# Transposed routed products, deeper store rings and paired first key products in a transformer block kernel

## What was changed

Five things are done. The products for gate and up of a routed tile exchange their operands: the weights become the stationary side, 32 products with 128 columns in place of 8 with 512, and their result is the transposed one, so that the transposes `turn_mid`, their bank and the copy `mrt` go. `yr` has 4 buffers in place of 2, `sh` has 8 in place of 3. The first group's GELUs wait for the stores of `yr` only at the four output tiles that share its memory. The second half of the first-layer weights is loaded from tile 73 on in place of tile 76. At the start, `x` tile 1 is loaded ahead of all key weights, tile 2's statistics come after the copies of the weights, and the key products of tiles 0 and 1 run chunk by chunk as the weights arrive.

```diff
+LAST_GU = [j for j in range(RT) if SHARED.index(("gu", NG - 1, 7)) in range(*units_of(j))][0]
...
     M = at(36, 4); yr = [M.alloc(f"yr{i}", [128, D], BF16) for i in range(2)]
+    M = at(152, 4); yr += [M.alloc(f"yr{i}", [128, D], BF16) for i in range(2, 4)]
...
-    sh = [M.alloc(f"sh{i}", [128, 512], BF16) for i in range(3)]
-    mrt = [M.alloc(f"mrt{i}", [128, 256], BF16) for i in range(2)]
+    M = at(168, 4); sh = [M.alloc(f"sh{i}", [128, 512], BF16) for i in range(4)]
+    M = at(196, 4); sh += [M.alloc(f"sh{i}", [128, 512], BF16) for i in range(4, 8)]
...
         load_x(0)
-        load_wk(0)
-        load_wk(1)
         load_x(1)
-        for k in range(2, 8):
+        for k in range(8):
             load_wk(k)
...
         w.wait_ge("small")
         turn_tile(0)
+        turn_tile(1)
         w.wait_ge("brep")
+        w.wait_ge("xt", 1)
         for k in range(8):
+            w.wait_ge("wk", k)
+            for i in range(2):
+                for h in range(2):
+                    last = t.matmul(PS[i][:, h * 512:(h + 1) * 512], chunk_of(xts[i], k, 128),
+                                    wk.ap()[:, k * D + h * 512:k * D + h * 512 + 512],
+                                    start=k == 0, stop=k == 7)
             w.wait_ge("wkr", k)
             for h in range(2):
-                last = t.matmul(PS[3][:, h * 512:(h + 1) * 512], chunk_of(brep, k, 128),
+                bias = t.matmul(PS[3][:, h * 512:(h + 1) * 512], chunk_of(brep, k, 128),
...
         def routed_gate_up(j):
...
-            for c in range(8):
-                last = t.matmul(pb[4], xgt[j % 2].ap()[:, c * 128:(c + 1) * 128],
-                                wrb[j % NW].ap()[:, c * 512:(c + 1) * 512], start=c == 0, stop=c == 7)
+            for m in range(4):
+                for c in range(8):
+                    last = t.matmul(pb[4][:, m * 128:(m + 1) * 128],
+                                    wrb[j % NW].ap()[:, c * 512 + m * 128:c * 512 + m * 128 + 128],
+                                    xgt[j % 2].ap()[:, c * 128:(c + 1) * 128], start=c == 0, stop=c == 7)
...
-        def turn_mid(j):
-            w.wait_ge("mr", j)
-            w.wait_ge("xgt", min(j + 1, RT - 1))
-            for c in range(2):
-                last = t.transpose(bank5b[:, c * 128:(c + 1) * 128], mr[j % 2].ap()[:, c * 128:(c + 1) * 128],
-                                   identb.ap())
-            last.then_inc(*count("pe", "mid_turned", j))
-
         def routed_down(j):
-            w.wait_ge("mrt", j)
+            w.wait_ge("mr", j)
...
-                    last = t.matmul(pb[6 + h], mrt[j % 2].ap()[:, c * 128:(c + 1) * 128],
+                    last = t.matmul(pb[6 + h], mr[j % 2].ap()[:, c * 128:(c + 1) * 128],
...
-            a, b = units_of(j)
-            shared_unit(a)
-            turn_mid(j)
-            for n in range(a + 1, b):
+            for n in range(*units_of(j)):
                 shared_unit(n)
...
-        for t in range(3):
+        for t in range(2):
             stats(t)
-        for t in range(2):
             offsets(t)
...
+        stats(2)
         offsets(2)
...
-                if hh >= 3:
-                    w.wait_ge("sh_stored", hh - 3)
-                v.tensor_copy(sh[hh % 3].ap(), pb[pair + 1]).then_inc(
+                if hh >= 8:
+                    w.wait_ge("sh_stored", hh - 8)
+                v.tensor_copy(sh[hh % 8].ap(), pb[pair + 1]).then_inc(
...
         def routed_out(j):
             w.wait_ge("routed_down", j, 1)
-            if j >= 2:
-                w.wait_ge("y_stored", j - 2)
-            v.tensor_copy(yr[j % 2].ap()[:, 512:1024], pb[7]).then_inc(*count("dve", "y", j, 1))
+            if j >= 4:
+                w.wait_ge("y_stored", j - 4)
+            elif j == 2:
+                for k in range(6):
+                    w.wait_ge("h2_stored", NO - 1 - k)
+            v.tensor_copy(yr[j % 4].ap()[:, 512:1024], pb[7]).then_inc(*count("dve", "y", j, 1))
...
         def gelu(g, o):
...
-                w.wait_ge("y_stored", RT - 1)
-                w.wait_ge("y_stored", RT - 2)
+                if o >= 28:
+                    for k in range(4):
+                        w.wait_ge("y_stored", RT - 1 - k)
...
-            if j == RT - 3:
+            if j == LAST_GU + 1:
                 w.wait_ge("gu", NG - 1, 7)
```

More of the change, by code:

```diff
@@ L293, in write_program @@
     mr = [M.alloc(f"mr{i}", [128, 256], BF16) for i in range(2)]
-    M = at(168, 4)
-    sh = [M.alloc(f"sh{i}", [128, 512], BF16) for i in range(3)]
-    mrt = [M.alloc(f"mrt{i}", [128, 256], BF16) for i in range(2)]
+    M = at(168, 4); sh = [M.alloc(f"sh{i}", [128, 512], BF16) for i in range(4)]
+    M = at(196, 4); sh += [M.alloc(f"sh{i}", [128, 512], BF16) for i in range(4, 8)]
     M = at(188, 8); xg = [M.alloc(f"xg{i}", [128, D], BF16) for i in range(4)]
@@ L453, in store_y @@
             w.wait_ge("y", j, 1)
-            e.dma_start(out=yr_d[t * 128:(t + 1) * 128, :], in_=yr[j % 2].ap()).then_inc(
-                *count(f"y_store{j % 2}", "y_stored", j, by=16))
+            e.dma_start(out=yr_d[t * 128:(t + 1) * 128, :], in_=yr[j % 4].ap()).then_inc(
+                *count(f"y_store{j % 4}", "y_stored", j, by=16))
         def turn_h(g):
@@ L468, in after_unit @@
                     e.dma_start(out=sh_d[i * 128:(i + 1) * 128, h * 512:(h + 1) * 512],
-                                in_=sh[(2 * i + h) % 3].ap()).then_inc(
-                        *count(f"sh_store{(2 * i + h) % 3}", "sh_stored", 2 * i + h, by=16))
+                                in_=sh[(2 * i + h) % 8].ap()).then_inc(
+                        *count(f"sh_store{(2 * i + h) % 8}", "sh_stored", 2 * i + h, by=16))
             elif q == 7 and g + 3 < NG:
@@ L491, in loads @@
             if i == 0:
-                for k in range(3):
+                for k in range(8):
                     w.wait_ge("sh_stored", 2 * NO - 1 - k)
                 w.wait_ge("routed_down", RT - 1, 1)
-                w.wait_ge("mid_turned", RT - 1)
-                w.wait_ge("y_stored", RT - 1)
-                w.wait_ge("y_stored", RT - 2)
+                for k in range(4):
+                    w.wait_ge("y_stored", RT - 1 - k)
                 for k in range(4):
@@ L547, in keys @@
                 for k in range(8):
-                    if i == 0 and h == 0:
-                        w.wait_ge("wk", k)
                     last = t.matmul(PS[i % 2][:, h * 512:(h + 1) * 512], chunk_of(xts[i % 3], k, 128),
@@ L601, in tensor @@
         turn_tile(0)
+        turn_tile(1)
         w.wait_ge("brep")
+        w.wait_ge("xt", 1)
         for k in range(8):
+            w.wait_ge("wk", k)
[4 more added lines that the diff above has]
+                                    start=k == 0, stop=k == 7)
             w.wait_ge("wkr", k)
             for h in range(2):
-                last = t.matmul(PS[3][:, h * 512:(h + 1) * 512], chunk_of(brep, k, 128),
+                bias = t.matmul(PS[3][:, h * 512:(h + 1) * 512], chunk_of(brep, k, 128),
                                 wkr.ap()[:, k * D + h * 512:k * D + h * 512 + 512],
                                 start=k == 0, stop=k == 7)
-        last.then_inc(*count("pe", "k_bias"))
+            if k == 7:
+                last.then_inc(*count("pe", "k", 1))
+                count.same(("k", 0), ("k", 1))
+        bias.then_inc(*count("pe", "k_bias"))
         for i in range(NT):
-            if i + 1 < NT:
+            if 2 <= i + 1 < NT:
                 turn_tile(i + 1)
-            keys(i)
+            if i >= 2:
+                keys(i)
             if i < NO:
@@ L777, in turn_tokens @@
             else:
-                w.wait_ge("mrt", j - 2) if j >= 2 else None
                 w.wait_ge("xgt", j - 1)
@@ L790, in routed_gate_up, with routed_down @@
                 w.wait_ge("mr", j - 1)
-            for c in range(8):
-                last = t.matmul(pb[4], xgt[j % 2].ap()[:, c * 128:(c + 1) * 128],
-                                wrb[j % NW].ap()[:, c * 512:(c + 1) * 512], start=c == 0, stop=c == 7)
+            for m in range(4):
[3 more added lines that the diff above has]
+                                    xgt[j % 2].ap()[:, c * 128:(c + 1) * 128], start=c == 0, stop=c == 7)
             last.then_inc(*count("pe", "routed", j))
-        def turn_mid(j):
+        def routed_down(j):
             w.wait_ge("mr", j)
-            w.wait_ge("xgt", min(j + 1, RT - 1))
-            for c in range(2):
-                last = t.transpose(bank5b[:, c * 128:(c + 1) * 128], mr[j % 2].ap()[:, c * 128:(c + 1) * 128],
-                                   identb.ap())
-            last.then_inc(*count("pe", "mid_turned", j))
-        def routed_down(j):
-            w.wait_ge("mrt", j)
             for h in range(2):
@@ L852, in second_layer @@
                     w.wait_ge("y", RT - 1, k)
-                w.wait_ge("mrt", RT - 1)
                 w.wait_ge("mr", RT - 1)
@@ L1319, in vector @@
             if j >= 2:
-                w.wait_ge("mid_turned", j - 2)
```

(32 more changed lines are left out.)

## What the kernel has to compute

```python
x = L0_attn_x
xn = _layernorm(x)
# attention: linear, feature map elu + 1, 16 heads of 64; then an MLP of width 4096
h = layer_norm(xn) ;  q, k, v = split(h @ qkv_w.T) ;  q, k = elu(q) + 1, elu(k) + 1
kv = einsum('bhnd,bhne->bhde', k, v) ;  z = 1 / (einsum('bhnd,bhd->bhn', q, k.sum(n)) + 1e-6)
y1 = xn + (einsum('bhnd,bhde->bhne', q, kv) * z) @ proj_w.T + proj_b
s  = y1 + gelu(layer_norm(y1) @ fc1_w.T + fc1_b) @ fc2_w.T + fc2_b
# experts: 2 shared of width 512, 16 routed of width 256, top 2 of a softmax router
shared = einsum(silu(xn @ wg_s) * (xn @ wu_s), wd_s)
routed = sum over the two chosen experts e of  w_e * ((silu(xn @ wg_r[e]) * (xn @ wu_r[e])) @ wd_r[e])
x = x + s * silu(shared + routed)
```

## The kernel as it stood

| what | before |
|---|---|
| spans of the eight cores | 2324.4 to 2369.7 us |
| mean granted TensorE clock, slowest core / core 3 | 0.983 / 0.992 |
| TensorE busy | 2237.0 us (94%) |
| VectorE, ScalarE, GpSimd busy | 1066.1, 857.5, 517.5 us |
| chain that ended last | PE 80%, DVE 8%, DMA 7%, issue 2%, ACT 2% |
| TensorE's first products (transposes of tile 0) | wait 30.7 us for `xn` |

### One profiled run, no edit

The page is one execution under the profiler, slowest core; times in us unless marked ns, Lnnn a source line. Parts: engine busy times, 40 slices in busy tenths (PEclk is TensorE's granted clock), DMA queues, the critical chain, the costliest instruction groups (busy, mean ns, idle before and its releaser), DMA issues.

```text
span 2369.7 us, 32655 instructions; the slowest of 8 cores (2324.4 to 2369.7 us)
## 1 busy us (share of the span) xinstructions
PE 2237.0 (94%) x11584; PEld 1051.6 (44%) x11584; DVE 1066.1 (45%) x1661; ACT 857.5 (36%) x1256; POOL 517.5 (22%) x378
## 2 busy tenths in 40 slices
PE   3799999999999998979999998999999999999998
PEld 1344444444444343434444443444444444444443
DVE  4877789974788822222222222050413232231414
ACT  5666544442655342323333332313122221313030
POOL 1565422230000022222222222020202111111202
PEclk9999999999999998989999999999999999999999
DMA  6876522235796756765564557931322223131412
GB/s 201 235 236 213 157 63 72 63 58 99 130 213 172 207 146 138 173 141 129 137 146 104 138 123 157 197 138 36 125 56 104 72 89 105 56 116 45 143 36 89
DMA packets 189280, 299.54 MB, mean 126 GB/s; under 512 B 89216, under 2 KB 97664, under 8 KB 185792
## 3 DMA queue, kind: packets, MB, share of 16 engines
q1 hardware_dynamic: 153504, 201.96, 27.6%
q0 software_dynamic: 35616, 95.50, 20.6%
HBM read 434.25 MB, written 96.21 MB: 224 GB/s over the span
## 4 chain that ended last, share of the span: by engine, by line
PE 80%; DVE 8%; DMA 7%; issue 2%; ACT 2%; SPq 1%; DVEq 0%; POOL 0%; POOLq 0%; ACTq 0%
PE ps L844 19%; PE ps L862 19%; PE ps L748 9%; PE ps L579 6%; PE ps L792 5%; PE ps L550 5%; PE ps L668 5%; PE ps L717 4%; PE ps L761 4%; DMA sh_d<-sh 3%; PE ps L810 3%; DMA yr_d<-yr 3%; DVE bst L893 2%; PE ps L782 1%; DVE kp L927 1%
## 5 line engine op out<-in xcount | busy, mean ns | idle before, releaser
L844 PE MATMUL ps<-h2t,fc 128*128 128x512 bf16 x2048 | 445.3, 380 | 0.0
L862 PE MATMUL ps<-fc,ge 128*128 128x512 bf16 x2048 | 443.3, 379 | 0.0
L844 PEld LDWEIGHTS ps<-h2t,fc 128*128 128x128 bf16 x2048 | 200.9, 98 | 243.5 <-issue 3.2
L862 PEld LDWEIGHTS ps<-fc,ge 128*128 128x128 bf16 x2048 | 200.4, 98 | 241.6
L1566 ACT ACTIVATE ge<-ps,f1c 128x512 bf16<-128x512 f32 x256 | 175.8, 687 | 294.9 <-PE ps L844 294.8
L579 PE MATMUL ps<-fk,xr 128*128 128x512 bf16 x1024 | 233.3, 382 | 8.9 <-DVE accf L950 6.5
L550 PE MATMUL ps<-wk,xts 128*128 128x512 bf16 x1024 | 234.3, 382 | 0.0
L1353 DVE SCALAR_TENSOR_TENSOR th<-th,acc 128x1024 f32<-128x1024 f32 x32 | 39.1, 1223 | 358.9 <-ACT th L1577 358.9
L1637 POOL DMA_INDIRECT wrb<-wr,widx x79 | 78.9, 999 | 541.2 <-PE ps L782 393.3
L1595 POOL TENSOR_TENSOR ksacc<-ksacc,fk 128x1024 f32<-128x1024 f32 x63 | 134.2, 2130 | 269.6 <-DVE fk L935 267.1
L1710 POOL TENSOR_TENSOR tt<-tt,y1d 128x1024 f32<-128x1024 f32 x32 | 67.8, 2118 | 497.7 <-DVE tt L1357 497.7
(11 more groups left out here) (181 smaller groups left out, 2589.7 us busy)
## 6 DMA issues: line engine op xcount, KB each, us to landing
xb<-x SPq DMA_DIRECT2D x64, 512.0 KB, 4.5
yr_d<-yr SPq DMA_DIRECT2D x79, 256.0 KB
xo<-x SPq DMA_DIRECT2D x32, 512.0 KB
out<-xo SPq DMA_DIRECT2D x32, 512.0 KB, 2.6
xn_d<-xn SPq DMA_DIRECT2D x32, 256.0 KB, 5.1
xr_d<-xr SPq DMA_DIRECT2D x32, 256.0 KB, 5.2
xt_d<-xts SPq DMA_DIRECT2D x32, 256.0 KB, 5.4
xp_d<-xpb SPq DMA_DIRECT2D x32, 256.0 KB, 2.2
```

The source lines that it names most:

```text
L844: last = t.matmul(pb[m % 4], fc1[c].ap()[:, o * 128:o * 128 + 128], h2t.ap()[:, c * 512:(c + 1) * 512], start=c == 0, stop=c == 7)
L862: last = t.matmul(PS[2 + i % 2][:, h * 512:(h + 1) * 512], ge[k].ap()[:, q * 128:q * 128 + 128], fc2[k // 4].ap()[:, k % 4 * D + h * 512:k ...
```

## Expected

TensorE was taken to bound the kernel wherever it isn't stalled. Terms: -49 (expert stage) - 9 + 5 (routed products) - 10 (start) = -63, about 2306 us, called 2310 us for stalls kept on the slowest core; range 2288 to 2345 us.

## Timing with the edit

The kernel now needs 1.8% less time.

The changed kernel takes 2328.77 us (median of 4 runs, 2325.36 to 2331.43) against 2368.44 us before. The ratio is 0.9824, 95% interval 0.9811 to 0.9838: about 40 us, or 1.8%, less. The forecast was 2310 us, range 2288 to 2345 us. A median counts every run, and a ratio leaves out those in which the cores of one die ran at a lower granted clock and took longer, as once with 2754.04 us before.

A forecast was written before the change was run, and what follows sets the result against it.

The forecast's parts named there:

- The stall and its path: Expert stage: TensorE idles 51 us for `xgt` and `mrt` because ScalarE and VectorE block on slow stores; deeper rings cover about 26 us.
- What removing the stall is worth: Expert stage: two thirds of 51 us idle plus 23 us of lost clock come back, -49 us.
- Earlier first-layer loads: zero: First-layer weights: loading them earlier is put at zero, since TensorE shows no wait there.
- GELU's later wait: zero, since TensorE shows no wait there: First group's GELUs: their later wait for stores of `yr` is put at zero.
- Exchanged operands, -9 + 5 us: Routed tiles: dropped transposes save 9 us; gate and up as 32 products, 1.79 against 1.73 us, cost 5 us over 79 tiles.
- the way to a slower kernel: Routed gate and up: 128-column products at weight-load pace, 98 ns each, +111 us, about 2416 us; slower by over 2% 0.04.
- Start, -10 us: Kernel start: weight copies follow the loads, keys start about 10 us earlier, and this carries to the end, -10 us.

## Review

### Why the prediction was right in its direction and range, and too large in its gain

The kernel went from 2368.44 to 2328.77 us, 40 us less, where 2310 us with a range of 2288 to 2345 us had been forecast. More than 2% faster had a chance of 0.66; the 1.8% fell in the band that had 0.30. The main cause is the ring of `yr`, four output buffers in place of two. With that ring alone put back to two buffers, the changed kernel took 2367.27 us, ratio 0.9976 (0.9957 to 0.9995) to the kernel before: practically the whole gain is gone. Put into the kernel before, the deep rings and the GELU's later wait bring most of it, ratio 0.9861 (0.9819 to 0.9903), about 33 us.

**The stall and its path: right.** The forecast said that TensorE's 51 us of idle time in the expert stage came from ScalarE and VectorE blocked on slow stores. A store of `yr` took 18.7 us in the chain before and 30.5 us in the run with its old ring; a ring of two covers about two tiles of 6.6 us. ScalarE copies into `yr` before it copies the next tile's tokens, so a late store stops TensorE's input. With four buffers stores are as slow, one on core 7 took 31.5 us, but none is left in the expert stage's chain on any core. The eight buffers of `sh` were counted with it; with that ring alone put back to three the kernel took 2331.06 us, interval overlapping the changed kernel's.

The Trainium skill, "DMA: Bandwidth & Descriptors", "Issuing engines are not separate DMA queues", says that DMAs started by different engines end on the same 16 DMA engines and interleave. The trace is in line with it: a store of `yr` from SyncE's queue had a median of 3.0 us from issue to landing over the changed kernel, and 22.1 us between 925 and 970 us, beside GpSimd's gathers and two loads of 1 MB (these lines are the page's and that window's, both of the changed kernel: KB each, us to landing).

```profile
yr_d<-yr SPq DMA_DIRECT2D x79, 256.0 KB, 3.0
```
```profile
yr_d<-yr SPq DMA_DIRECT2D x5, 256.0 KB, 22.1
xtg<-xt_d SPq DMA_DIRECT2D x1, 1024.0 KB, 30.6
fc<-fc1T POOLq DMA_DIRECT2D x1, 1024.0 KB, 25.4
...
wrb<-wr,widx POOLq DMA_INDIRECT x5, 20.4
```

How much of a store's delay comes from the other engines' transfers and how much from its own queue is open: the load of `xtg` went out on SyncE's queue 0.5 us ahead of a store, and that store landed 31.5 us after its issue, the load 30.6 us after its own.

**What removing the stall is worth: too large, and this is the term that missed.** The forecast took two thirds of 51 us idle and 23 us of lost clock, 49 us. The expert stage got 31 us shorter in the mean of the cores, 3 us of them from the exchanged operands, so the term measured about 28 us. On core 7 TensorE's waits fell from 48 to 28 us, and the mean granted clock rose from 0.96 to 0.98, 12 us of the 580 us looked at. The forecast had no wait for weights that come late once stores no longer hold TensorE: it now waits 8 to 26 us per core for the gathered expert weights, 25.5 us on the slowest, where that core waited 4.5 us before. On that core 17.0 us are one wait behind the moved first-layer loads (next paragraph). The other 8.5 us fall in stretches in which the stores are slow too. The gathers in the chains of the eight cores took 18 to 34 us, and each is issued three tiles, about 20 us, ahead of its use.

**"Earlier first-layer loads: zero": wrong in its reason.** Moved from tile 76 to tile 73, four loads (8 MB read in float32, 4 MB as they land) stand ahead of the gathers for the last two routed tiles in GpSimd's queue, and TensorE waits 8 to 18 us for these. With the loads put back to tile 76 that wait is gone and the expert stage is 15 us shorter, but 11 us return as a wait for the first-layer weights. The kernel took 2321.04 us, 8 us less by the medians, with overlapping intervals. That either order has its wait is shown; the net cost of the move, 3 to 8 us, is not settled.

**"GELU's later wait: zero, since TensorE shows no wait there": wrong in its reason.** The slowest core showed none before; core 3 had 2.6 us. Stores already held the expert stage there: on the slowest core one of `sh` did until 1469.8 us, and the first layer began at 1472.7 us. With deep rings alone in the kernel before (2349.81 us) TensorE waited 12 to 14 us for a GELU on every core; relaxing that wait made the MLP stage 15 us shorter (ratio 0.9861 against 0.9920). In the changed kernel, whose first-layer weights are loaded earlier, the old wait costs about 3 us by the trace.

**Exchanged operands, -9 + 5 us: right.** Back in the old orientation the kernel took 2331.47 us, 3 us more and within the intervals, and the expert stage took 3.1 us more. The 32 products took 1.79 us, as priced from the 64 earlier ones, and not the 3.1 us of the way to a slower kernel. The Trainium skill, "TensorE: Matmul & The Clock Gate", "Back-to-back issue gap", gives about 81 ns as the sustained pace for products of 128 columns with a weight load each; an estimate from that figure has the exchange cost 0.86 us a tile. The trace differs, 1.79 us over 32 is 56 ns, and it decides.

**Start, -10 us: right in size, in part by luck.** The forecast had the keys start about 10 us earlier and all of it kept. The first key products start at 22.2 us in place of 43.4 us (core 7 now, core 1 before), 21 us earlier, of which 9 us are left at the start of the query stage. The forecast had TensorE as the bound from about 95 us on; in both traces the chain still runs through a store of `xp_d` then, from 105.44 to 114.74 us before and from 97.77 to 107.24 us now. With the old start the kernel took 2334.89 us, 6 us more.

### What to carry to other kernels

When an engine empties banks in a fixed order, a slow store of one ring holds back everything behind it in that order, TensorE's next input too. Size rings by the store's time in the worst burst (here 20 to 31 us), not by its median (3 us), and find which ring counts by putting each back alone. A wait that shows no idle time may only be hidden by the stall that you are about to remove; go through every wait on the same resource before calling it free. Prefetching in bulk on the queue that also carries just-in-time gathers delays the gathers behind it; prefetching later made the next stage wait instead.

### What the runs showed of the hardware that was not expected

- A stall is paid for twice: after about 6 us without work, the granted clock was 0.50 for the next 3.5 us, so that 32 products took 3.57 us in place of 1.79 us.
- Weight gathers and token gathers landed after 5.8 and 6.6 us (medians, 850 to 880 us) and after 20.4 us both between 925 and 970 us. What starts such a burst was not looked into.
- 96 units of 3.45 us and 79 tiles of 1.79 + 0.86 + 0.45 us make 576 us. The changed kernel's best core took 588.8 us for the expert stage; with the first-layer loads at tile 76 again core 0 took 576.6 us.
